# A two-stage residual kernel on one Trainium2 core: down bias moved in GpSimd's rounds, sort of samples cut in five, other rows for the last two samples, first x on ScalarE's queue

## Chip, core and metric

One core of one Trainium2 chip runs the program. The metric is the device time of one execution in microseconds. The kernel before takes 690.52 us, the median of three executions (690.28 to 690.83). The profiled execution took 691.89 us; its profile spans 690.1 us of that.

## What is computed

The reference, cut to what matters (32 samples of 128 rows and 512 columns, float32, 8 experts, hidden width 1024):

```python
# stage 0, cond_8 is (32, 8)
out = jnp.einsum('btc,oc->bto', x, W_base) + b_base
h = jnp.einsum('btc,erc->bter', x, As)                 # rank 16 for each of 8 experts
lora = jnp.einsum('bter,eor,be->bto', h, Bs, w)
x = x + out + lora * SCALING
# stage 1, one expert for each sample
expert = jnp.argmax(opcode_onehot, axis=-1)
up = jnp.einsum('bsd,bhd->bsh', x, W_up[expert]) + b_up[expert][:, None, :]
gate = jnp.einsum('bsd,bhd->bsh', x, W_gate[expert]) + b_gate[expert][:, None, :]
hidden = jax.nn.silu(up) * gate
x = x + jnp.einsum('bsh,bdh->bsd', hidden, W_down[expert]) + b_down[expert][:, None, :]
```

## The kernel before

**Splitting.** Every float32 product is made of three passes in a reduced format: high by high, high by low, low by high (`product`, lines 938 to 940). ScalarE writes the high part of an operand (an activation Copy), VectorE the low part (a subtraction, `subtract`, line 721). TensorE has 2880 such matmuls of 128x512 and, ahead of them, `WARM` matmuls on zeros.

**Stage 0** goes over 8 groups of 4 samples (`group`). In a group TensorE first makes the low-rank product (`low_part`), then the base product over four pieces k and four output blocks m, then adds the low-rank part; VectorE scales the low-rank result (line 759), ScalarE and VectorE split it (`low_hi`, `low_lo`), VectorE adds bias and residual (line 775) and transposes the result into `turned` (`turn`, line 748), which SyncE stores to `nat_scratch` (`store_turned`, four DMAs). ScalarE stores the result as `x1_scratch`. In the first group the weights `l0` and x arrive in pieces, all issued by SyncE: piece, x, piece, x. In groups 1 to 6 the first expert's weights (12 chunks of 512 KB) are loaded by SyncE, two in a group, and split by ScalarE and VectorE.

**Sort.** Samples are worked in order of their experts. VectorE computes that order, in some 60 small instructions on one partition, in the first group: `sort_samples` ahead of the low-rank scaling, `make_table` between the residual and `turn`. The table gives each sample's number, a word of flags, each run's expert and its first sample. `table_ready` releases SyncE's weight loads of stage 1, GpSimd and ScalarE.

**Stage 1** goes over the 32 sorted samples. Step s on TensorE is four quarters (up and gate of two halves, 48 matmuls) for sample s and then `down` (24 matmuls) for sample s-2. There is one split copy of an expert's 12 weight chunks (`w_hi`, `w_lo`); chunks 0 to 7 are up and gate, 8 to 11 are down. Where a new run (the samples of one expert) begins, chunks are split again as soon as TensorE has used the old ones. VectorE in step s: low part of chunks 5 to 7 if the run begins here, `seed_down(s-2)` (residual plus down bias into the accumulator, line 803), `hidden_low(s-2)`, low part of chunks 8 to 11 if sample s-2 begins a run, then `gated(s, 0)`, transposition, `x1_low(s+1)` and so on, in this order and behind each other's waits. ScalarE has the like order. `x1_low(s+1)` releases the first quarter of the next sample.

**GpSimd** does nothing but load the weights and biases of the later runs. Its loop over rounds r (line 387) is, in order: read the first sample of run r; if there is a run r+1: wait until the up and gate biases of run r have been used, `load_bias` for run r+1 (1 MB), chunks 0 to 7 of run r+1, each held back until its buffer has been split and until the chunk two before it has landed; then chunks 8 to 11 of run r; then `load_bias_down` of run r (256 KB), which `seed_down` of that run's first sample waits for.

**Tail.** After step 31 come `down(30)` and `down(31)` with nothing between. ScalarE's `hidden_high(30)` writes `hid_hi`, which `down(29)` still reads, so it waits for it; then `finish(29)` (line 524), then the high parts of the last run's chunks 8 to 11 (line 536). Here the runs begin at samples 0, 5, 9, 15, 21, 23, 25 and 30 (worked out from when GpSimd issues each run's bias): runs 4 and 5 (from 21 and 23) and run 7 (from 30) have two samples each.

## Time and profile before

| | before |
|---|---|
| median of 3 executions | 690.52 us |
| profiled execution / its span | 691.89 / 690.1 us |
| TensorE busy | 666.6 us, 97% |
| VectorE busy | 366.9 us, 53% |
| ScalarE busy | 300.4 us, 44% |
| GpSimd busy | 54.0 us, 8% |
| DMA | 146.49 MB, 212 GB/s over the span |

The span begins with the first instruction of the program and ends with the last store. An engine's busy time is what its instructions cover; a matmul's row lasts 0.39 us though the next starts 0.23 us after it, so TensorE's busy share can't tell how much a stall costs; the times at which its matmuls start can. "Idle before" in a row is the time in which the engine was idle ahead of that instruction, with what released it.

### The profile page before, as it was taken

The numbers are of one execution on the slowest core, as the hardware profiler recorded it, in microseconds if no ns is written. First come the engines' busy times: TensorE is split into PE (matmuls) and PEld (weight loads), VectorE is DVE, ScalarE is ACT, GpSimd is POOL, SyncE is SP. The second block draws the span as 40 slices with busy tenths as digits, with TensorE's granted clock in tenths as the row PEclk, the third lists the DMA queues.
The fourth block names the chain that finished last, engine by engine and source line by source line (L and its number), as shares of the span: only waits on it lengthen the run. The fifth ranks groups of instructions, "written<-read, shape, count | busy, mean of one in ns | idle before, by whom it ended". The sixth has DMA issues, their size and how long they took to land.

```text
span 690.1 us, 11250 instructions
## 1 busy us (share of the span) xinstructions
PE 666.6 (97%) x2891; PEld 545.9 (79%) x2891; DVE 366.9 (53%) x500; ACT 300.4 (44%) x432; POOL 54.0 (8%) x109
## 2 busy tenths in 40 slices
PE   8999999999999999999999999999999979699978
PEld 5777878878888888888888888888888768588866
DVE  5868586643337364636335544337477471535632
ACT  5114143323346356435336444346476542436422
POOL 0000000001002100110001110001111211100000
PEclk9999999999999999999999999999999999899997
DMA  8178888759767956893347873357889697663240
GB/s 275 62 220 262 289 293 267 220 151 302 257 206 254 268 178 214 253 302 128 106 160 227 246 254 119 119 173 250 250 293 299 232 322 248 205 205 107 98 146 31
DMA packets 78275, 146.49 MB, mean 212 GB/s; under 512 B 7089, under 2 KB 42930, under 8 KB 76338
## 3 DMA queue, kind: packets, MB, share of 16 engines
q1 hardware_dynamic: 59040, 82.86, 38.5%
q0 software_dynamic: 13888, 54.53, 24.2%
q10 hardware_dynamic: 5330, 8.93, 3.8%
q14 instruction: 14, 0.11, 0.1%
q8 instruction: 3, 0.05, 0.0%
HBM read 104.35 MB, written 41.94 MB: 212 GB/s over the span
## 4 chain that ended last, share of the span: by engine, by line
PE 66%; DMA 20%; DVE 5%; issue 4%; SPq 2%; POOLq 1%; ACT 1%; DVEq 0%; ACTq 0%; POOL 0%
PE bank L938 22%; PE bank L940 22%; PE bank L939 22%; DMA raw<-l_w 10%; DMA raw_late<-l_w 5%; DMA x_scratch<-xg 3%; DMA l_raw<-l_w 1%; DVE xg L775 1%; DMA nat_scratch<-turned 1%; SPq L242 1%; DMA bias<-l_b 1%; DVE turned L748 1%; DVE w_lo L721 1%; DVE x_lo L721 0%; POOLq L214 0%
## 5 line engine op out<-in xcount | busy, mean ns | idle before, releaser
L488 ACT ACTIVATE bank<-bias 128x512 f32 (+1 forms) x128 | 76.6, 599 | 112.8 <-DVE hidden L815 82.4
L938 PE MATMUL bank<-w_hi,hid_split 128*128 128x512 f32 x248 | 99.5, 401 | 13.8 <-DVE w_lo L721 13.8
L940 PE MATMUL bank<-w_hi,x_split_odd 128*128 128x512 f32 x264 | 102.7, 389 | 0.0
L938 PE MATMUL bank<-w_hi,x_split_even 128*128 128x512 f32 x264 | 102.7, 389 | 0.0
L939 PE MATMUL bank<-w_lo,x_split_even 128*128 128x512 f32 x264 | 102.7, 389 | 0.0
L938 PE MATMUL bank<-w_hi,x_split_odd 128*128 128x512 f32 x256 | 99.7, 389 | 1.2 <-DVE x_split_odd L721 1.2
L815 DVE TENSOR_TENSOR hidden<-bank,early 128x512 f32<-128x512 f32 x64 | 44.2, 690 | 105.0 <-PE bank L940 105.0
L939 PE MATMUL bank<-w_lo,x_split_odd 128*128 128x512 f32 x256 | 99.6, 389 | 0.0
L940 PE MATMUL bank<-w_hi,x_split_even 128*128 128x512 f32 x256 | 99.6, 389 | 0.0
L939 PE MATMUL bank<-w_lo,hid_split 128*128 128x512 f32 x248 | 99.0, 399 | 0.0
L940 PE MATMUL bank<-w_hi,hid_split 128*128 128x512 f32 x248 | 98.8, 399 | 0.0
L721 DVE TENSOR_TENSOR w_lo<-raw,w_hi 128x1024 fp32r<-128x1024 f32 x54 | 63.6, 1210 | 36.4 <-ACT w_hi L536 21.0
L504 ACT ACTIVATE hid_split<-late 128x1024 fp32r<-128x1024 f32 x31 | 32.9, 1062 | 108.3 <-PE bank L940 102.1
L938 PEld LDWEIGHTS bank<-w_hi,hid_split 128*128 128x128 f32 x248 | 48.2, 194 | 25.2 <-DVE w_lo L721 10.7
L803 DVE TENSOR_TENSOR bank<-row,bias 128x512 f32<-128x512 f32 x32 | 22.4, 699 | 79.9 <-DMA bias<-l_b 32.5
L938 PE MATMUL bank<-x_hi,l_hi 128*128 128x512 f32 x160 | 62.3, 390 | 0.8 <-DVE x_lo L721 0.8
L940 PE MATMUL bank<-x_hi,l_lo 128*128 128x512 f32 x160 | 62.3, 389 | 0.0
L939 PE MATMUL bank<-x_lo,l_hi 128*128 128x512 f32 x160 | 62.2, 389 | 0.0
L518 ACT ACTIVATE early<-bank 128x512 f32<-128x512 f32 x64 | 37.9, 592 | 52.1 <-PE bank L940 52.1
L829 DVE TENSOR_TENSOR hid_split<-late,hid_split 128x1024 fp32r<-128x1024 f32 x31 | 37.9, 1222 | 40.4 <-ACT hid_split L504 40.4
L939 PEld LDWEIGHTS bank<-w_lo,x_split_even 128*128 128x128 f32 x264 | 49.5, 188 | 10.4
L940 PEld LDWEIGHTS bank<-w_hi,x_split_odd 128*128 128x128 f32 x264 | 49.5, 188 | 10.3
(101 smaller groups left out, 869.4 us busy)
## 6 DMA issues: line engine op xcount, KB each, us to landing
raw<-l_w POOLq DMA_DIRECT2D x42, 512.0 KB, 4.7
raw_late<-l_w POOLq DMA_DIRECT2D x42, 512.0 KB, 5.3
late<-hid_scratch SPq DMA_DIRECT2D x124, 128.0 KB, 3.2
nat_scratch<-turned SPq DMA_DIRECT2D x32, 256.0 KB, 4.7
bias<-l_b POOLq DMA_DIRECT2D x8, 1024.0 KB, 5.9
row<-nat_scratch SPq DMA_DIRECT2D x32, 256.0 KB, 3.1
hid_scratch<-late SPq DMA_DIRECT2D x16, 512.0 KB, 3.6
hid_scratch<-late_odd SPq DMA_DIRECT2D x16, 512.0 KB, 2.7
```

Of the source, the lines that this page charges most:

```text
L242: sp.dma_start(nat_dram[bass.ds(g * GS, GS), :, :, i].rearrange("s j b n -> b (s j) n"), turned[i * QUAD:(i + 1) * QUAD, :].rearrange("b ( ...
L488: nc.scalar.activation(q_ps[q][:, :], bias[:, bass.ds((run % 2) * BIAS + q * N, N)], ACT.Copy).then_inc(q_seeded, 1)
L504: nc.scalar.activation(hid_hi[:, :].rearrange("p (k i a) -> p i k a", k=KH, i=NQ), hid_t[:, :].rearrange("p (i k a) -> p i k a", k=KH, i=N ...
L518: nc.scalar.activation(act_up[:, :], q_ps[2 * half][:, :], ACT.Silu).then_inc(silu_ready, 1)
L721: return nc.vector.tensor_tensor(lo, whole, hi.bitcast(F32), ALU.subtract)
L748: nc.vector.transpose(turned[:, sample].rearrange("p (j k a) -> p k j a", j=NQ, k=KD), xg[n][:, sample].rearrange("p (k j b) -> p k j b", ...
L803: nc.vector.tensor_tensor(d_ps[n][:, :].rearrange("t (k i a) -> t k i a", k=KD, i=NQ), resid[:, :].rearrange("t (i k a) -> t k i a", k=KD, ...
L815: nc.vector.tensor_tensor(hidden[:, :], q_ps[2 * half + 1][:, :], act_up[:, :], ALU.mult).then_inc(h_ready, 1)
L829: nc.vector.tensor_tensor(hid_lo[:, :].rearrange(by_quad, k=KH, i=NQ), hid_t[:, :].rearrange("p (i k a) -> p i k a", k=KH, i=NQ), hid_hi[: ...
L938: nc.tensor.matmul(dst, still_hi, moving_hi, start=first and not onto, stop=False, skip_group_check=onto)
L939: nc.tensor.matmul(dst, still_hi, moving_lo, start=False, stop=False, skip_group_check=onto)
L940: return nc.tensor.matmul(dst, still_lo, moving_hi, start=False, stop=last, skip_group_check=onto)
```

## The change

Seven parts.
1. GpSimd: in each round `load_bias_down` of run r moves from the end of the round to its head, ahead of the load of the next run's bias, and gets a wait for `h_ready` (the value of VectorE's `gated(start_before + 1, 0)`), since the place that it writes was read by `seed_down` up to then. The head of a round now reads three table entries in place of one; the one read of `start_before` in the middle goes.
2. VectorE: the sort is cut in five: `first_expert` after `turn` of group 0, `sort_samples`, `find_runs`, `make_words` and `make_run_table` after `turn` of groups 1 to 4. Its work rows `wide` move from the raw chunks to x1's place. `table_ready` is 1 after the first piece (an entry of its own, `T_FIRST`), 2 after the last.
3. SyncE: the first run's chunks wait for the first expert alone, after the store of group 0. The store of the last group's `turned` (four DMAs) goes behind the load of x1 for sample 2; VectorE's wait for that store in step 0 goes; GpSimd waits for it at chunk 4 only.
4. First group: the first x piece is issued by ScalarE ahead of its table load; the first `l0` piece is cut into 128 and 512 columns; the high and low parts are made in the order in which they arrive; TensorE starts the low-rank part of piece 0 with the high parts alone.
5. One warm matmul less.
6. Tail: the split hidden rows of samples 30 and 31 go to the place of the raw chunks, so that ScalarE's high part for sample 30 doesn't wait for `down(29)`, and nothing waits for the x splits' place.
7. VectorE: in the tail the low part for the last sample is made behind `seed_down(31)`.

```diff
-WARM = 11
+WARM = 10
...
-        wide = [place(f"wide{n}", B * E, offset=raw_at + 4 * n * B * E, parts=1) for n in range(2)]
+        wide = [place(f"wide{n}", B * E, offset=x1_0_at + 4 * n * B * E, parts=1) for n in range(2)]
...
+        tail_hi_0, tail_lo_0, tail_hi_1, tail_lo_1 = over(raw_at, "hid_tail", [H, H, H, H], F32R)
+        tail_hi, tail_lo = [tail_hi_0, tail_hi_1], [tail_lo_0, tail_lo_1]
...
+            if n < 2:
+                return slice(0, ER) if n == 0 else slice(ER, L0C)
+            return slice((n - 1) * L0C, min(n * L0C, L0W))
...
-            sp.dma_start(l0_raw[:, l0_piece(0)], l0_w[:, l0_piece(0)]).then_inc(l0_loaded[0], 16)
-            for k in range(KD):
-
+            def load_l0(n):
+                sp.dma_start(l0_raw[:, l0_piece(n)], l0_w[:, l0_piece(n)]).then_inc(l0_loaded[n], 16)
+
+            load_l0(0)
+            load_l0(1)
+            for k in range(1, KD):
                 sp.dma_start(xk(xg[0], k), xk(x_t[0], k)).then_inc(x_first[k], 16)
-                sp.dma_start(l0_raw[:, l0_piece(k + 1)], l0_w[:, l0_piece(k + 1)]).then_inc(l0_loaded[k + 1], 16)
+                load_l0(k + 1)
+            load_l0(KD + 1)
...
-            sp.wait_ge(table_ready, 1)
-            first = entry(sp, T_EXPERT, 0, E - 1)
-            for g in range(G):
+            for g in range(G - 1):
                 store_turned(g)
                 if g + XB < G:
                     load_x(g + XB, g % XB, g // XB + 1)
+                if g == 0:
+                    sp.wait_ge(table_ready, 1)
+                    first = entry(sp, T_FIRST, 0, E - 1)
...
-                if not ahead_ends:
+                if not ahead_ends and start != 0:
...
+            sp.wait_ge(table_ready, 2)
+            sp.wait_ge(x1_loaded[1], 16)
+            sp.wait_ge(x1_lo_ready, 1)
+            load_x1(2, 0)
+            store_turned(G - 1)
             sp.wait_ge(nat_stored, 16 * NQ * G)
...
-            first = entry(pool, T_EXPERT, 0, E - 1)
+            first = entry(pool, T_FIRST, 0, E - 1)
             load_bias(first, 0)
             load_bias_down(first, 0)
+            pool.wait_ge(table_ready, 2)
...
-                pool.wait_ge(nat_stored, 16 * NQ * G)
                 pool.wait_ge(x1_stored[2], 16 * 2)
                 pool.wait_ge(bias_loaded, 16)
                 for c in range(EARLY):
+                    if c == FIRST_RING:
+                        pool.wait_ge(nat_stored, 16 * NQ * G)
...
                     start = pool.value_load(table[0:1, bass.ds(r + T_START, 1)], min_val=1, max_val=B)
+                    start_before = pool.value_load(table[0:1, bass.ds(r + (T_START - 1), 1)], min_val=0, max_val=B)
+                    expert = entry(pool, T_EXPERT, r, E - 1)
+                    pool.wait_ge(h_ready, start_before * 2 + 3)
+                    pool.wait_ge(bias_down_loaded, r * 16)
+                    load_bias_down(expert, (r % 2) * BIAS)
                     with pool.If(runs > r + 1):
                         expert = entry(pool, T_EXPERT, r + 1, E - 1)
                         pool.wait_ge(q_seeded, start * 4)
...
-                    start_before = pool.value_load(table[0:1, bass.ds(r + (T_START - 1), 1)], min_val=0, max_val=B)
                     for c in range(UG, CHUNKS):
                         wait_converted(c, start_before)
                         if c >= UG + 2:
                             wait_landed(c - 2, r)
                         load_chunk(expert, c)
-                    pool.wait_ge(bias_down_loaded, r * 16)
-                    load_bias_down(expert, (r % 2) * BIAS)
...
+            act.dma_start(xk(xg[0], 0), xk(x_t[0], 0)).then_inc(x_first[0], 16)
             act.wait_ge(one_ready, 1)
...
+            l0_high(0)
             for k in range(KD):
-                l0_high(k)
                 act.wait_ge(x_first[k], 16)
                 x_high(0, 0, k)
-            l0_high(KD)
+                l0_high(k + 1)
+            l0_high(KD + 1)
...
+            act.wait_ge(table_ready, 2)
             act.dma_start(x1[0][:, :], x1_dram[0]).then_inc(x1_loaded[0], 16)
...
-            def last_hidden_high():
-
-                act.wait_ge(hid_loaded, B * 16 * NQ)
-                nc.scalar.activation(x1_split[0][:, :].rearrange("p (k i a) -> p i k a", k=KH, i=NQ),
-                                     last_hid_t[:, :].rearrange("p (i k a) -> p i k a", k=KH, i=NQ), ACT.Copy).then_inc(hid_hi_ready, 1)
+            def tail_hidden_high(s, n, turned_rows):
+
+                act.wait_ge(hid_loaded, s * 16 * NQ + 16 * NQ)
+                act.wait_ge(early_ready, B * EARLY)
+                nc.scalar.activation(tail_hi[n][:, :].rearrange("p (k i a) -> p i k a", k=KH, i=NQ),
+                                     turned_rows[:, :].rearrange("p (i k a) -> p i k a", k=KH, i=NQ), ACT.Copy).then_inc(hid_hi_ready, 1)
...
-            hidden_high(B - 2)
+            tail_hidden_high(B - 2, 0, hid_t)
             finish(B - 3, 1)
...
             last_down(B - 2)
-            last_hidden_high()
+            tail_hidden_high(B - 1, 1, last_hid_t)
...
-            def sort_samples():
+            def first_expert():
...
+                then(nc.vector.tensor_scalar(key[:, 0:1], first8, -1.0, float(E), ALU.mult, ALU.add))
+                then(nc.vector.tensor_copy(sort_rows_i[0:1, 2 * B:2 * B + 1], key[:, 0:1]))
+                nc.vector.tensor_single_scalar(table[0:1, T_FIRST:T_FIRST + 1], sort_rows_i[0:1, 2 * B:2 * B + 1], E - 1, ALU.bitwise_and)\
+                  .then_inc(table_ready, 1)
+
+            def sort_samples():
...
-            def make_table():
-
+            keys_i, behind_i = sort_rows_i[0:1, 2 * B:3 * B], sort_rows_i[0:1, 3 * B:4 * B]
+            behind, changed, run, shifted, after = ordered, key, other, spare, cond[0:1, 0:B]
+
+            def find_runs():
...
+            def make_words():
...
+            def make_run_table():
...
-                if first:
-                    sort_samples()
+            def group(g, n, weights=None, first=False, last=False, sorting=None):
+
                 dve.wait_ge(low_done, g + 1)
                 if not first:
@@ -775,24 +807,26 @@
                     nc.vector.scalar_tensor_tensor(xk(xg[n], m), base_ps[m][:, :].rearrange("p (s t) -> p s t", s=GS),
                                                    base_b[:, m:m + 1], xk(xg[n], m), ALU.add, ALU.add)\
                       .then_inc(x1_made, 1)
-                if first:
-                    make_table()
                 turn(g, n)
+                if sorting is not None:
+                    sorting()
...
+            group(0, 0, first=True, sorting=first_expert)
             for g in range(1, G - 1):
-                group(g, g % XB, weights=(2 * g - 2, 2 * g - 1))
+                group(g, g % XB, weights=(2 * g - 2, 2 * g - 1),
+                      sorting={1: sort_samples, 2: find_runs, 3: make_words, 4: make_run_table}.get(g))
...
-                    dve.wait_ge(nat_stored, 16 * NQ * G)
...
+                tail_hidden_low(s, n, hid_t if s < B - 1 else last_hid_t)
...
+                def first_low_part():
+                    into = low_ps[:, :].rearrange("p (s t) -> p s t", s=GS)
+                    pe.wait_ge(l0_hi_ready, 1)
+                    pe.wait_ge(x_hi_ready, 1)
+                    nc.tensor.matmul(into, l0_hi[:, 0:ER], xk(x_hi, 0), start=True, stop=False)
+                    pe.wait_ge(l0_lo_ready, 1)
+                    nc.tensor.matmul(into, l0_lo[:, 0:ER], xk(x_hi, 0), start=False, stop=False)
+                    pe.wait_ge(x_lo_ready, 1)
+                    nc.tensor.matmul(into, l0_hi[:, 0:ER], xk(x_lo, 0), start=False, stop=False)
...
-                    if first:
-                        pe.wait_ge(l0_lo_ready, k + 1)
+                    if first and k > 0:
                         pe.wait_ge(x_lo_ready, k + 1)
+                        pe.wait_ge(l0_lo_ready, k + 2)
                         low_part(k)
+                    elif first:
+                        first_low_part()
+                        pe.wait_ge(l0_lo_ready, 2)
...
-            down(B - 2, 0)
-            down(B - 1, 1, x1_split[0], x1_split[1])
+            down(B - 2, 0, tail_hi[0], tail_lo[0])
+            down(B - 1, 1, tail_hi[1], tail_lo[1])
```

## Rows read from the trace of the kernel before

**Rows 1.** The view of waits, TensorE: waited for, us in total, times, longest

```profile
PE bank L938 <- DVE w_lo L721: 13.8, 3, 5.8
```

**Rows 2.** Busy time by windows: stretch, length, TensorE busy (matmuls), others, PEclk, DMA share, GB/s

```profile
155.00:476.00 321.00, 321.00 (x1418) 265.79 (x1417) 151.79 (x180) 149.97 (x220) 28.53 (x54) 1.00 0.66 210
555.50:559.40 3.90, 3.88 (x10) 3.06 (x11) 3.90 (x4) 0.00 (x0) 0.53 (x1) 0.56 1.04 299
595.80:600.40 4.60, 4.55 (x11) 3.60 (x12) 4.57 (x5) 0.47 (x1) 1.05 (x2) 0.52 0.88 251
672.90:678.70 5.80, 5.77 (x14) 4.54 (x15) 5.03 (x5) 2.41 (x3) 0.00 (x0) 0.50 0.00 0
```

**Rows 3.** Timeline of the start: start us, us, engine, line, operation, idle before

```profile
5.67 0.63 ACT L423 ACTIVATE x_hi<-xg 128x512 fp32r<-128x512 f32 x1 [0.90 <-DMA xg<-x_t]
...
7.17 0.47 PE L938 MATMUL bank<-x_hi,l_hi 128*128 128x512 f32 x1 [0.78 <-DVE x_lo L721]
```

**Rows 4.** Timeline, TensorE and VectorE in groups 0 to 4 of stage 0

```profile
19.36 0.69 DVE L759 TENSOR_TENSOR low<-bank,lora_w 128x512 f32<-128x512 f32 x1
...
21.59 0.47 PE L938 MATMUL bank<-low_hi,l_hi 128*128 128x512 f32 x1 [0.54 <-DVE low_lo L721]
...
26.40 0.16 DVE L679 TENSOR_SCALAR sort_rows<-sort_rows 1x32 f32<-1x32 f32 x1
...
34.90 2.47 DVE L748 STREAM_TRANSPOSE turned<-xg 128x512 f32<-128x512 f32 x4
...
39.39 0.50 PE L938 MATMUL bank<-low_hi,l_hi 128*128 128x512 f32 x1 [1.23 <-DVE low_lo L721]
...
56.41 0.50 PE L938 MATMUL bank<-low_hi,l_hi 128*128 128x512 f32 x1 [0.40 <-DVE low_lo L721]
...
90.02 0.50 PE L938 MATMUL bank<-low_hi,l_hi 128*128 128x512 f32 x1 [0.68 <-DVE low_lo L721]
```

**Rows 5.** Timeline between stages, samples 0 and 1: ScalarE, VectorE, TensorE, SyncE's queue

```profile
151.06 0.63 ACT L483 ACTIVATE x_split_odd<-early 128x512 fp32r<-128x512 f32 x1 [1.04 <-DMA early<-x_scratch]
...
152.12 0.71 DVE L822 STREAM_TRANSPOSE late<-hidden 128x512 f32<-128x512 f32 x1 [3.95 <-DMA nat_scratch<-turned]
...
154.07 0.50 PE L938 MATMUL bank<-w_hi,x_split_odd 128*128 128x512 f32 x1 [1.19 <-DVE x_split_odd L721]
...
155.39 0.33 SPq L282 DMA_DIRECT2D hid_scratch<-late  x1
...
163.50 1.84 SPq L291 DMA_DIRECT2D late<-hid_scratch  x4
```

**Rows 6.** Timeline where runs 5 and 6 begin: down of samples 23 and 25

```profile
555.52 0.53 PE L938 MATMUL bank<-w_hi,hid_split 128*128 128x512 f32 x1 [4.04 <-DVE w_lo L721]
...
592.02 1.06 ACT L536 ACTIVATE w_hi<-raw_late 128x1024 fp32r<-128x1024 f32 x1 [1.69 <-DMA raw_late<-l_w]
...
592.83 0.70 DVE L803 TENSOR_TENSOR bank<-row,bias 128x512 f32<-128x512 f32 x1 [17.47 <-DMA bias<-l_b]
...
594.57 4.62 DVE L721 TENSOR_TENSOR w_lo<-raw_late,w_hi 128x1024 fp32r<-128x1024 f32 x4
...
595.85 0.79 PE L938 MATMUL bank<-w_hi,hid_split 128*128 128x512 f32 x1 [5.81 <-DVE w_lo L721]
...
601.41 0.69 DVE L721 TENSOR_TENSOR x_split_even<-x,x_split_even 128x512 fp32r<-128x512 f32 x1 [0.86 <-issue]
```

**Rows 7.** Chain that ended last, GpSimd's head of round 6: start, us, what

```profile
548.00 0.29 POOLq L389
...
548.76 0.28 POOLq L214
...
550.23 0.09 POOL bias L345
```

**Rows 8.** Timeline of the tail, ScalarE and TensorE

```profile
669.04 1.06 ACT L504 ACTIVATE hid_split<-late 128x1024 fp32r<-128x1024 f32 x1 [7.62 <-PE bank L940]
...
672.93 0.77 PE L938 MATMUL bank<-w_hi,hid_split 128*128 128x512 f32 x1 [3.99 <-DVE w_lo L721]
```

35 lines of the change are left out of this document (15 added, 20 removed).

## The prediction, made before the changed kernel ran

> **What bounds the kernel.** I read the windows first, for the pace of TensorE; then its waits; then, at each wait, the timeline of the engines that it hangs on; last the chain of waits around the two longest. From 155 to 476 us TensorE has no idle time, at 321.00/1418 = 0.2264 us for a matmul, granted clock 1.00 [rows 2]; I use 0.227. The 2880 matmuls at that pace are 654 us. So only what interrupts the row of matmuls can be won, some 36 us with both ends of the span. An interruption costs its idle time, plus 0.16 (a row lasts 0.39, its slot 0.23), plus about 0.1 for the first matmul after it. After the long ones there is more: 10, 11 and 14 matmuls take 3.90, 4.60 and 5.80 us, at a granted clock near half [rows 2], which at 0.227 each is 1.6, 2.1 and 2.6 us too much. After idle times of up to 1.23 us the clock stayed up.
>
> The interruptions: the start, first matmul at 7.17 [rows 3]; four before `low_lo` in groups 0, 1, 2 and 4 [rows 4]: 0.54, 1.23, 0.40 and 0.68 idle, that is 0.78, 1.50, 0.66 and 0.95, together 3.9; sample 1, 1.19 idle, 1.46 [rows 5]; and three on the low part of down weights, 13.8 us in the view of waits [rows 1]: at sample 23 4.04 idle, 5.8 with the slow matmuls; at sample 25 5.81, 8.1; at sample 30 3.99, 6.8 [rows 6, 8].
>
> **Start.** In front, x is issued second by SyncE and its split starts at 5.67; the low part follows at once and TensorE starts at 7.17, its base product three matmuls later, at 7.94. ScalarE can issue x 0.45 earlier, as first on its queue, so the high part starts near 5.2. TensorE then makes the low-rank part while the 512 columns are split: 5.2 + 0.6 (x high) + 0.6 (weights high) + 0.8 (weights low) = 7.2 to 7.3 for the base product. Gain 0.6. The next pieces must hold this pace; x and weights for k=1 come in by about 9.7 and are wanted at 10.0, so a gain of 0 is one end, 1.2 the other (x arrives alone, earlier).
> The Trainium skill speaks against a larger gain ("DMA: Bandwidth & Descriptors", "Issuing engines are not separate DMA queues"): copies started by different engines run on the same 16 DMA engines and interleave, and a second issuing engine saves only the issue time. By that rule the gain would be the 0.45 of issue alone.
>
> **Stage 0.** The sort in group 0 holds `low` back to 19.36, though its last product was ready at 18.3; without it `low_lo` is ready before TensorE asks. From 26.40 to 34.90 the table holds `turn` back and group 1's `low` with it [rows 4]. Now 3.2 us of `first_expert` (11 instructions of 0.2 to 0.45) come after `turn`, before group 1's `low` by some 4 us of slack. The chunk loads of SyncE, queued behind the table, go out near 31 in place of 42; groups 2 and 4 were late because VectorE's and ScalarE's weight splits waited for those chunks, and so `low` did. Both go. What is added to groups 1 to 4 is 2.9, 3.7, 1.6 and 3.3 us on VectorE, behind `turn`. VectorE's own work in a group is some 11.4 us of 16.3, and its `low_lo` must be ready 13.6 into the next group. With 3.7 more it is ready at 12.5, so the cover is 1.1 us; in group 4 about 1.5. Gone, this would cost its excess once. I take the whole 3.9, with 2.4 as the low end (one stall of the size of group 1's comes back).
>
> **Samples 0 and 1.** VectorE's transposition at 152.12 waited for the store of `turned`, and `x1_low(1)` stands behind it; its high part was made at 151.06 to 151.69 [rows 5]. With the wait gone x1's low part is made by 152.4, and TensorE, at 152.72, finds it. The gain is 1.46, at least 1.1. But the store's four DMAs now go out after x1 has landed, near 151, and SyncE waits for them to land, near 158. Behind that wait stand the load of the residual for sample 0, the store of its hidden rows (155.39 before) and their reload, which came 8.1 us later [rows 5]. The store moves to about 160, the reload to 165 to 168, the rows are split by 172 to 176, and TensorE wants them for `down(0)` at 174.5. I charge 0.5, between 0 and 1.6.
>
> **Down bias.** At sample 25 VectorE sat 17.47 us, to 592.83, until the bias had landed; it then had `seed_down`, `hidden_low` and four chunks to do in a row, 6.3 us [rows 6]. With the bias there a round earlier, these are done when their data comes, and the stall at sample 23 goes: its first chunk is split before 551.3, when TensorE wants it. A smaller wait takes its place: VectorE has the fourth chunk at about 554.6 and, 2.9 us later, x1's low part of sample 26 (601.41 + 0.69 - 599.19 in the other round), so 0.3 to 1.1 us are lost there. At sample 25 the weights themselves are late, as GpSimd's loads since 479 each follow the landing of an earlier one. So I follow the last chunk. Its high part started at 592.02 [rows 6]. GpSimd's head of a round gets longer: a table read is 0.76 (548.00 to 548.76), from read to issue it is 1.47 [rows 7]; two more reads and one more such issue, less the old bias issue, make 1.9; the read that goes in the middle gives 0.8 back. Over rounds 4 to 6 that is -0.8 + 1.9 - 0.8 + 1.9 - 0.8 = 1.5. So: 592.0 + 1.5 + 1.1 (high) + 1.2 (low) + 2.9 (to x1's low part) + 0.1 = 598.8 for the first matmul of sample 28. Before it was 595.85 + 24 x 0.227 + 2.1 = 603.4. Both stalls together: 4.6, not 13.9. The ends are 6.1 (no shift) and 1.5 (twice the shift, and the clock slow once more behind the gap). The new wait for `h_ready` asks for VectorE's half step 5.5 us into samples 22 and 24, about 498 and 530; GpSimd begins round 5 near 503 and round 6 at 548.00 [rows 7]. The wait holds nothing while that order lasts.
>
> **Tail.** ScalarE's high part of the hidden rows, 1.06 long, stands on the path at 669.04 [rows 8]; the rows were there by 660, so it moves under `down(29)`. `finish` and the chunks start 0.96 earlier, and TensorE goes on at 671.97, not 672.93. The slow matmuls behind it (2.6) I leave, as the idle time is still about 3.0 us and no row stands between 1.2 and 4.0. Gain 1.0, from 0.5 to 3.6. The low part for the last sample, now behind `seed_down(31)`, is ready at about 677, when `down(30)` at full clock would end; at the slow clock it has 2 us to spare.
>
> **One warm matmul less** costs and gives nothing if the clock is up when the first real one starts.
> The Trainium skill says ("TensorE: Matmul & The Clock Gate", "What's actually happening") that the throttled clock is the default and activity releases it; so less activity in front could leave real matmuls slow. That is the third rival.
>
> **Sum.** 0.6 + 3.9 + 1.46 - 0.5 + 4.6 + 1.0 = 11.1 us. The profiled execution would take 691.9 - 11.1 = 680.8; the median of the runs lies 1.4 below it, so the prediction is 690.5 - 11.1 = 679.4.
>
> **Rivals.**
> (1) The chunks set the end more than I think: each load follows a landing, so a later issue meets other traffic, and the slow clock comes back behind the gap at 25. Then the bias gives 1.5, and the time is 682.5. For it: 299 and 251 GB/s in the windows there [rows 2].
> (2) The shorter gap in the tail no longer brings the clock down: 2.6 more, 676.8. For it: 3.0 us idle in place of 4.0. Against: it's closer to 4.0 than to 1.2.
> (3) Slower than before: the clock isn't up when group 0 starts, with its gaps between single low-rank matmuls and one warm matmul less, and stays down. A slow matmul costs 5.80/14 - 0.227 = 0.19. To eat 11.1 us it takes 58 of them, nearly all 69 up to the end of group 0; the sign turns there, and all 69 take 13.1 and give 692.5, 2.0 slower than before. Rows 2 show 10 to 14 at most after a restart.
> (4) The stores moved behind x1 delay the hidden rows by more: 1.6 and a slow first step, 681.5.
> (5) The change doesn't do what it says in stage 0: the cut sort makes VectorE late in two groups, and 3.9 becomes 0.9: 682.4.
>
> **Chances.** Forecast 0.52, (1) 0.15, (2) 0.15, (3) 0.03, (4) 0.08, (5) 0.07. The range runs from 675.2 (tail at full clock and every term at its good end but one) to 684.0 ((1) with a part of (4) or (5)). This measurement can tell a change of about 0.2%, 1.4 us, from none. Faster by more than that 0.96, within 0.01, slower 0.03.
>
> **What would show it.** The first base matmul at 7.3; no idle time before `low_hi,l_hi` in any group; no wait of `seed_down` on a bias; first matmul of sample 28 some 4.6 us nearer to that of sample 21 than before; idle time at 25 about 3.7 with the last run's chunk landing as its cause; in the tail 3.0 idle. Wrong it would be if TensorE waits for `low_lo` again, if `down(0)` starts late by over 1 us, or if the loads of rounds 5 and 6 are late by more than 1.5.

## The result, and the profile after

The changed kernel takes 685.66 us, the median of 20 executions (680.15 to 696.63); the kernel before, executed in turn with it, 691.27 (687.86 to 695.1, 20 executions). The ratio is 0.9911, with a 95% interval of 0.9888 to 0.9933: faster by 6.2 us, 4.6 to 7.7. Ratios, here and below, leave out executions more than 1.5% above the fastest of their kernel: four of the changed kernel here, four of seven in e1, and one of the kernel before, at 2384 us, beside e13 and e14. The forecast was 11.1 us, the range 675.2 to 684.0, and the time lies above it. The profiled execution of the changed kernel was the slowest of all, 696.63 us with a span of 695.0, so its total can't be set against the 690.1 of before; its parts can, and further profiles of the same kernel and of relatives of it stand beside them below.

The view of waits of the changed kernel, TensorE (waited for, us in total, times, longest):

```profile
PE bank L969 <- DVE w_lo L755: 14.4, 4, 8.3
PE bank L969 <- DVE hid_split L863: 5.7, 1, 5.7
PE bank L969 <- DVE x_split_even L755: 2.8, 2, 1.4
```

`low_lo` and `x_split_odd`, which stand behind the waits of [rows 4] and [rows 5], are gone. `hid_split` is new, and the waits for down weights [rows 1] have not shrunk.

Timeline of TensorE after the change, all rows with 0.3 us or more of idle time from the first real matmul on (start us, us, operation, idle before):

```profile
6.74 0.76 PE L985 MATMUL bank<-x_hi,l_hi 128*128 128x512 f32 x1 [0.77 <-ACT x_hi L444]
...
177.66 0.79 PE L969 MATMUL bank<-w_hi,hid_split 128*128 128x512 f32 x1 [5.66 <-DVE hid_split L863]
...
561.35 0.50 PE L969 MATMUL bank<-w_hi,hid_split 128*128 128x512 f32 x1 [2.34 <-DVE w_lo L755]
...
564.43 0.49 PE L969 MATMUL bank<-w_hi,x_split_even 128*128 128x512 f32 x1 [1.41 <-DVE x_split_even L755]
...
600.26 0.80 PE L969 MATMUL bank<-w_hi,hid_split 128*128 128x512 f32 x1 [8.35 <-DVE w_lo L755]
...
609.91 0.49 PE L969 MATMUL bank<-w_hi,x_split_even 128*128 128x512 f32 x1 [1.41 <-DVE x_split_even L755]
...
678.95 0.47 PE L969 MATMUL bank<-w_hi,hid_tail 128*128 128x512 f32 x1 [3.45 <-DVE w_lo L755]
```

These answer to [rows 3] to [rows 6] and [rows 8]. No such wait is left between the start and 177 us. Then TensorE waits 5.66 us for the split hidden rows of sample 0; here the prediction had charged 0.5.

The same profile's windows behind the three longest stalls (stretch, length, TensorE busy (matmuls), the other engines, granted clock, DMA share, GB/s):

```profile
177.60:181.20 3.60, 3.54 (x9) 2.82 (x10) 3.12 (x5) 2.73 (x5) 0.00 (x0) 0.51 0.59 147
600.20:604.30 4.10, 4.04 (x10) 3.21 (x11) 2.02 (x3) 1.06 (x1) 0.58 (x2) 0.50 0.68 233
678.90:682.90 4.00, 3.96 (x11) 3.12 (x11) 4.00 (x5) 2.43 (x3) 0.00 (x0) 0.57 0.02 8
```

As before the change [rows 2], each long stall is followed by some ten matmuls at a granted clock of 0.50 to 0.57; behind the new one that adds 1.6 us (3.60 - 9 x 0.227).

Every kernel here has the same 2880 real matmuls in the same order, so the start of the n-th matmul can be set side by side in two profiles. The table gives stretches between such starts, in us, from the timelines: to group 1, the other groups, sample 0, samples 1 and 2 with `down(0)` (27.2 without a stall), samples 21 to 28, and from sample 31 to the last matmul.

| profile | to group 1 | groups 1 to 7 | sample 0 | to sample 3 | 21 to 28 | tail |
|---|---|---|---|---|---|---|
| before | 24.40 | 117.44 | 12.23 | 27.34 | 128.33 | 33.95 |
| changed | 24.96 | 114.24 | 10.88 | 34.76 | 131.31 | 32.30 |
| changed, second profile (e1) | 23.51 | 114.24 | 10.88 | 35.56 | 127.10 | 33.42 |
| forecast | 23.0 | 114.3 | 10.8 | 27.8 | 123.7 | 33.0 |

### The profile page after: what moved, and what is told of

Its sections match the earlier page's. It is cut to its first block, busy times and chain, and to the rows that moved or that the text cites. A ratio compares the mean times of both kernels' runs of the same rounds, so it can differ in the third digit from the quotient of the medians.

```text
span 695.0 us, 11292 instructions
## 1 busy us (share of the span) xinstructions
PE 666.5 (96%) x2890; PEld 546.3 (79%) x2890; DVE 367.3 (53%) x504; ACT 301.7 (43%) x433; POOL 54.0 (8%) x109
## 4 chain that ended last, share of the span: by engine, by line
PE 73%; DMA 19%; issue 3%; POOLq 1%; DVE 1%; SPq 1%; ACT 1%; DVEq 0%; ACTq 0%; POOL 0%
PE bank L969 24%; PE bank L970 24%; PE bank L971 24%; DMA raw<-l_w 8%; DMA raw_late<-l_w 6%; DMA nat_scratch<-turned 1%; DMA late<-hid_scratch 1%; DMA hid_scratch<-late 1%; DMA xg<-x_t 1%; POOLq L220 0%; DMA x_scratch<-xg 0%; DVE xg L807 0%; DVE w_lo L755 0%; DMA early<-x_scratch 0%; ACT w_hi L560 0%
## 5 line engine op out<-in xcount | busy, mean ns | idle before, releaser
L969 PE MATMUL bank<-w_hi,hid_split 128*128 128x512 f32 x240 | 95.5, 398 | 16.6 <-DVE w_lo L755 11.0
L969 PE MATMUL bank<-w_hi,x_split_even 128*128 128x512 f32 x256 | 99.8, 390 | 2.8 <-DVE x_split_even L755 2.8
L971 PE MATMUL bank<-w_hi,x_split_even 128*128 128x512 f32 x256 | 99.6, 389 | 0.0
L970 PE MATMUL bank<-w_lo,x_split_even 128*128 128x512 f32 x256 | 99.6, 389 | 0.0
L969 PE MATMUL bank<-w_hi,x_split_odd 128*128 128x512 f32 x256 | 99.6, 389 | 0.0
L971 PE MATMUL bank<-w_hi,x_split_odd 128*128 128x512 f32 x256 | 99.6, 389 | 0.0
L970 PE MATMUL bank<-w_lo,hid_split 128*128 128x512 f32 x240 | 94.8, 395 | 0.0
L971 PE MATMUL bank<-w_hi,hid_split 128*128 128x512 f32 x240 | 94.6, 394 | 0.0
L969 PEld LDWEIGHTS bank<-w_hi,hid_split 128*128 128x128 f32 x240 | 46.0, 192 | 27.8 <-DVE w_lo L755 12.2
L755 DVE TENSOR_TENSOR w_lo<-raw_late,w_hi 128x1024 fp32r<-128x1024 f32 x42 | 49.3, 1220 | 26.8 <-ACT w_hi L560 26.8
L969 PEld LDWEIGHTS bank<-w_hi,x_split_even 128*128 128x128 f32 x256 | 48.1, 188 | 13.6 <-issue 3.7
L971 PEld LDWEIGHTS bank<-w_hi,x_split_even 128*128 128x128 f32 x256 | 48.1, 188 | 10.0
```

The source lines that it names most:

```text
L755: return nc.vector.tensor_tensor(lo, whole, hi.bitcast(F32), ALU.subtract)
L969: nc.tensor.matmul(dst, still_hi, moving_hi, start=first and not onto, stop=False, skip_group_check=onto)
L970: nc.tensor.matmul(dst, still_hi, moving_lo, start=False, stop=False, skip_group_check=onto)
L971: return nc.tensor.matmul(dst, still_lo, moving_hi, start=False, stop=last, skip_group_check=onto)
```

## Experiments

Ratios are to the kernel before, executed on the same chip in turn with each kernel. Executions of one kernel spread over 3 to 16 us, so differences of under 2 us are read from the stretches above, not from the times.

**The changed kernel again (e1).** No edit.

> The changed kernel once more, unchanged, to see which of its stalls stay. In its first profile (span 695.0 us) sample 0's down products wait 5.66 us for the split hidden rows, and the first matmul of sample 28 comes 131.3 us after that of sample 21 (128.3 before). Theory A: both come from the change itself, the first from the stores of the last group that now go ahead of the hidden rows on SyncE. It expects the first stall again (4 to 7 us idle) in this profile. Rival B: they are a bad execution, since the runs spread from 680 to 697 us; it expects a first stall under 1 us and 124 us between samples 21 and 28, as the prediction had it. Time: 685 us, between 680 and 692.

Measured: ratio 0.984 (0.980 to 0.989), from three of its 7 executions only; the plain medians are 689.81 and, for the kernel before, 691.49. The 20 executions above are the better measure. The profile waits 5.57 us at the same place and has 11 slow matmuls behind it; samples 21 to 28 take 127.1, not 131.3. So the first stall belongs to the change, as theory A has it, and 4 us of the second stretch come and go from one execution to the next, which neither theory had. The stall is not a matter of a bad execution: the profile of e4, which has the same order of stores and loads and took 688.06 us, has it with 5.87 us.

SyncE's queue in this second profile:

```profile
146.62 3.89 SPq L252 DMA_DIRECT2D nat_scratch<-turned  x4
158.32 0.37 SPq L281 DMA_DIRECT2D row<-nat_scratch  x1
158.74 0.43 SPq L293 DMA_DIRECT2D hid_scratch<-late  x1
165.46 1.96 SPq L302 DMA_DIRECT2D late<-hid_scratch  x4
```

VectorE's low part of these rows starts at 174.64 there. The last group's four stores take from 146.6 to 158, and only then does the hidden rows' own store go out, though the rows were ready near 150.

**Hidden rows' store ahead of the wait (e2).** On the changed kernel:

```diff
             load_x1(2, 0)
             store_turned(G - 1)
-            sp.wait_ge(nat_stored, 16 * NQ * G)
...
                 if start == 0:
+                    store_turned_hidden(s, n)
+                    sp.wait_ge(nat_stored, 16 * NQ * G)
                     load_resid(0)
...
-                store_turned_hidden(s, n)
+                if start != 0:
+                    store_turned_hidden(s, n)
```

> The changed kernel, but SyncE issues the store of sample 0's hidden rows before it waits for the stores of the last group's transposed rows; only the residual load of sample 0 stays behind that wait. Theory A (the wait on SyncE's queue delays the hidden rows): their store is issued near 152 us in place of 160.5, the stall at sample 0's down products falls from 5.7 us idle to under 1, and the time falls by 4 to 7 us against the run above. Rival C (the DMA traffic of the 1 MB moved store and GpSimd's chunk loads slows the store and the reload, wherever they stand): the rows come at most 2 us earlier and the stall stays above 3 us.

Measured: 680.56 us (675.90 to 683.48), ratio 0.9845 (0.9813 to 0.9877).

```profile
146.61 3.26 SPq L252 DMA_DIRECT2D nat_scratch<-turned  x4
150.31 0.94 SPq L293 DMA_DIRECT2D hid_scratch<-late  x1
157.58 0.37 SPq L281 DMA_DIRECT2D row<-nat_scratch  x1
158.90 2.05 SPq L302 DMA_DIRECT2D late<-hid_scratch  x4
```

The store goes out at 150.31 and the reload 6.6 us earlier than in the profile before it; TensorE has no idle time there. Theory A holds. But the store now takes 8.6 us (150.31 to 158.90), not 6.7: the traffic matters too, and the rows are split 0.3 us ahead of need. The forecast for the time of the changed kernel, 679.4, is about what this one reaches. In time the gain doesn't show against e1, executed in turn with this kernel: the three executions kept there have the same ratio, while its plain median is 9.2 us higher. It shows against the 20 executions (0.9911, 0.9888 to 0.9933).

**The same kernel again (e5)**, as the base of e6, e7 and e8.

> The changed kernel with the hidden rows' store ahead of the wait, a second time, as the kernel that the next three differ from by one part each. Its first profile had no idle time of TensorE between 20 and 578 us, 119.5 us between the first matmuls of samples 21 and 28, and the split rows of sample 0 ready 0.3 us before TensorE wanted them. If the cover is really that thin, some execution shows a short wait at sample 0's down products (0 to 2 us). Time: 681, ratio to before 0.985.

Measured: 679.04 us (676.69 to 681.87), ratio 0.9822 (0.9797 to 0.9846). This profile has 2.86 us idle at sample 0's down products, more than the 0 to 2 that I expected: the cover was as thin as it looked.

```profile
172.72 0.79 PE L971 MATMUL bank<-w_hi,hid_split 128*128 128x512 f32 x1 [2.86 <-DVE hid_split L865]
```

**The bias part alone, on the kernel before (e3).** The new head of the round, nothing else:

```diff
                     start = pool.value_load(table[0:1, bass.ds(r + T_START, 1)], min_val=1, max_val=B)
+                    start_before = pool.value_load(table[0:1, bass.ds(r + (T_START - 1), 1)], min_val=0, max_val=B)
+                    expert = entry(pool, T_EXPERT, r, E - 1)
+                    pool.wait_ge(h_ready, start_before * 2 + 3)
+                    pool.wait_ge(bias_down_loaded, r * 16)
+                    load_bias_down(expert, (r % 2) * BIAS)
...
-                    pool.wait_ge(bias_down_loaded, r * 16)
-                    load_bias_down(expert, (r % 2) * BIAS)
```

> The kernel before with one part of the change alone: the down bias at the head of GpSimd's rounds, with its wait, and the table reads that go with it. Theory D (the weights' own DMA stream sets the end, and the longer head only shifts it): seed_down never waits for a bias, samples 21 to 28 take 124 to 126 us in place of 128.3, and the time is 3 to 5 us below the kernel before. Rival E (the move makes the stream itself slower, by bringing the 1 MB bias and the next chunks together with TensorE's and SyncE's earlier traffic): 128 to 132 us between samples 21 and 28, time within 1 us of before or slower by up to 3.

Measured: 687.74 us (683.38 to 692.26, 12 executions), ratio 0.9946 (0.9922 to 0.9969), 3.7 us less. Samples 21 to 28 take 123.93. Theory D: 124 to 126 and 3 to 5 us less were expected. VectorE in this profile, samples 23 and 25:

```profile
546.36 0.69 DVE L805 TENSOR_TENSOR bank<-row,bias 128x512 f32<-128x512 f32 x1
...
548.10 4.62 DVE L723 TENSOR_TENSOR w_lo<-raw_late,w_hi 128x1024 fp32r<-128x1024 f32 x4
...
575.09 0.70 DVE L805 TENSOR_TENSOR bank<-row,bias 128x512 f32<-128x512 f32 x1 [5.87 <-DMA row<-nat_scratch]
...
588.05 2.41 DVE L723 TENSOR_TENSOR w_lo<-raw_late,w_hi 128x1024 fp32r<-128x1024 f32 x2 [11.13 <-ACT w_hi L538]
...
592.55 1.23 DVE L723 TENSOR_TENSOR w_lo<-raw_late,w_hi 128x1024 fp32r<-128x1024 f32 x1 [2.08 <-ACT w_hi L538]
```

At 25 `seed_down` is done by 575.8, where it had sat 17.47 us for the bias [rows 6]; now the chunks themselves are what VectorE waits for, through ScalarE.

**The bias part undone (e6)**, on the kernel with the hidden rows first: the lines above the other way round.

> The run above with the down bias put back to the end of GpSimd's rounds, and its wait and the added table reads gone. Theory D (the bias wait was worth what the prediction said, 4.6 us, and the loads limit the rest): the two stalls before the down products of samples 23 and 25 come back with seed_down waiting for the bias, 127 to 130 us between samples 21 and 28, and the time is 3 to 6 us higher. Rival E (with TensorE earlier, the DMA stream alone sets the end, and the place of the bias matters by under 1.5 us): 122 to 124 us and a time within 1.5 us.

Measured: 684.59 us (682.36 to 688.18), ratio 0.9914 (0.9886 to 0.9943), 5.5 us above e5, the kernel that it differs from, executed in turn with it. Samples 21 to 28 take 127.57. `seed_down` waits for the bias again:

```profile
543.33 0.70 DVE L837 TENSOR_TENSOR bank<-row,bias 128x512 f32<-128x512 f32 x1 [2.53 <-DMA bias<-l_b]
...
586.04 0.70 DVE L837 TENSOR_TENSOR bank<-row,bias 128x512 f32<-128x512 f32 x1 [20.40 <-DMA bias<-l_b]
```

Rival E expected a difference of under 1.5 us and falls.

**The bias in the middle of the round (e7)**, ahead of chunks 8 to 11; the five lines at the head go, so the head is as short as before:

```diff
                     expert = entry(pool, T_EXPERT, r, E - 1)
+                    start_before = pool.value_load(table[0:1, bass.ds(r + (T_START - 1), 1)], min_val=0, max_val=B)
+                    pool.wait_ge(h_ready, start_before * 2 + 3)
+                    pool.wait_ge(bias_down_loaded, r * 16)
+                    load_bias_down(expert, (r % 2) * BIAS)
                     for c in range(UG, CHUNKS):
```

> The run above it with the down bias loaded in the middle of the round, ahead of chunks 8 to 11, where the expert and the run's first sample are read anyway, so that the head of a round is as short as before. Theory D (the longer head is what delays the stream, 1.4 us a round by GpSimd's issue times): the next run's bias is issued 2.3 us after the last chunk in place of 4.8, samples 21 to 28 take 1 to 3 us less than with the bias at the head, the time falls by as much. Rival E (the stream is limited by its transfers, which overlap): no difference beyond 1 us; or slower, as the 256 KB bias then stands in front of chunk 8.

Measured: 687.30 us (682.06 to 689.08), ratio 0.9929 (0.9902 to 0.9957): 8 us slower than with the bias at the head (e5, 679.04). Samples 21 to 28 take 129.55, not 121.57. ScalarE's high parts of run 5's down chunks wait for the transfers:

```profile
546.94 1.06 ACT L561 ACTIVATE w_hi<-raw_late 128x1024 fp32r<-128x1024 f32 x1 [4.25 <-DMA raw_late<-l_w]
548.76 1.06 ACT L561 ACTIVATE w_hi<-raw_late 128x1024 fp32r<-128x1024 f32 x1 [0.76 <-DMA raw_late<-l_w]
553.55 1.06 ACT L561 ACTIVATE w_hi<-raw_late 128x1024 fp32r<-128x1024 f32 x1 [3.74 <-DMA raw_late<-l_w]
555.66 1.06 ACT L561 ACTIVATE w_hi<-raw_late 128x1024 fp32r<-128x1024 f32 x1 [1.05 <-DMA raw_late<-l_w]
```

The chunks land later, and sample 23 stalls again. GpSimd issues the first two down chunks together and the third when the first has landed; here in e7 and then in e5:

```profile
540.28 1.21 POOL L357 DMA_DIRECT2D raw_late<-l_w  x2
547.54 0.53 POOL L357 DMA_DIRECT2D raw_late<-l_w  x1 [6.05 <-DMA raw_late<-l_w]
```

```profile
536.38 1.19 POOL L357 DMA_DIRECT2D raw_late<-l_w  x2 [7.47 <-issue]
541.27 0.53 POOL L357 DMA_DIRECT2D raw_late<-l_w  x1 [3.70 <-DMA raw_late<-l_w]
```

Behind the bias that is 7.3 us, without it 4.9, and the issue of the bias takes 0.7 more. The head is shorter, as expected: 2.7 us from the last chunk to the next run's bias, not 4.8. My reason for this run (a shorter head must win) falls: what stands directly in front of the awaited chunks costs more than the table reads. These terms make some 3 us in a round; how they add up to the 8 us is not followed through the rounds.

**The last group's rows stored at once (e8)**, with the hidden rows first:

```diff
+            store_turned(G - 1)
             for m, stores in enumerate((3, 4, 2)):
...
             load_x1(2, 0)
-            store_turned(G - 1)
```

> The changed kernel with the hidden rows first, and the last group's transposed rows stored at once, as before the change, in place of behind the load of x1 for sample 2; VectorE's wait for that store stays away. Theory H (moving the store was not needed: VectorE's wait was the whole of the 1.46 us at sample 1): sample 1 starts 10.9 us after sample 0, the store lands near 147, the reload of sample 0's hidden rows is earlier by 2 to 5 us, and the time is equal or 0 to 1 us lower. Rival I (the store takes the DMA engines from the load of x1 for sample 1): sample 1 starts 0.5 to 2 us later.

Measured: 680.73 us (674.77 to 682.39), ratio 0.9834 (0.9797 to 0.9871). Sample 0 takes 10.88 us, as with the stores behind the load of x1, so rival I falls; the hidden rows' low part starts at 163.83, in place of 168.84 and 171.24, 5.9 us before TensorE's down products at 169.71. The reload goes out at 155.28, 3.6 and 3.9 us earlier than in e2 and e5. The moved store brought nothing: removing VectorE's wait for it was the whole gain.

**Only GpSimd's loads held back (e9)**, on the changed kernel itself:

```diff
+                pool.wait_ge(nat_stored, 16 * NQ * G)
                 pool.wait_ge(x1_stored[2], 16 * 2)
...
-                    if c == FIRST_RING:
-                        pool.wait_ge(nat_stored, 16 * NQ * G)
```

> The changed kernel with one line of GpSimd's back: its first chunk for the second run waits for the last group's stored rows, as before the change, in place of chunk 4. SyncE's order stays as in the changed kernel. Theory A (the queue order on SyncE is the cause of the wait at sample 0's down products, some 8 us of delay of the hidden rows' store): the store of the rows lands perhaps 1 to 3 us earlier, since less runs beside it, but the idle time there stays at 3 us or more. Rival C (the wait is caused by GpSimd's chunk loads, which now start 5 us earlier and take the DMA engines): the idle time falls under 1 us.

Measured: 681.44 us (680.68 to 684.94), ratio 0.9871 (0.9832 to 0.991).

```profile
172.34 0.49 PE L968 MATMUL bank<-w_hi,hid_split 128*128 128x512 f32 x1 [1.92 <-DVE hid_split L862]
```

1.92 us idle, where three profiles with the loads free have 5.57, 5.66 and 5.87. The last group's stores land by 155.34, not 158.32. Neither theory is right alone: the queue order leaves 1.9 and the traffic of GpSimd's chunk loads makes 3.7 of it, by this one profile.

**Both (e13)**, the hidden rows first and the loads held:

> Both at once on the changed kernel: hidden rows' store ahead of the wait on SyncE, and GpSimd's first chunk held until the last group's rows have landed. If the two causes add (each takes away a part of the delay), the split rows of sample 0 are there 2 us or more before TensorE wants them, no idle time, and the time is 678 to 680. If the order alone was the cause, the rows come when they did with the order alone (0 to 2.9 us late), and the time is that of the fifth run, 679 to 681.

Measured: 679.57 us (677.93 to 684.80), ratio 0.986 (0.982 to 0.990). No idle time; the low part starts at 164.63, 5.4 us before TensorE's down products, so the causes add. All four combinations are measured: 5.7 us idle with neither, 0 to 2.9 with the order alone, 1.9 with the hold alone, none with both.

**At once and held (e14):**

> The kernel that stores the last group's rows at once (hidden rows first), with GpSimd's first chunk held until they have landed, as before the change. They land near 147, when x1 for sample 1 does too, so the hold costs GpSimd nothing; expected no idle time at sample 0's down products, sample 1 10.9 us after sample 0, and the same time as without the hold, 679 to 681, ratio 0.982 to 0.985. If the earlier chunk loads did harm there too, it is 1 to 2 us lower.

Measured: 678.95 us (677.70 to 680.22, 5 executions), ratio 0.983 (0.9795 to 0.9865). No idle time at sample 0's down products, and sample 1 comes 10.88 us after sample 0. It is the lowest median and the narrowest spread here, 12 us below the kernel before, but its interval covers that of e5 and overlaps that of e8.

**Sort in one piece in group 1 (e10)**, on the kernel with the hidden rows first:

```diff
-                      sorting={1: sort_samples, 2: find_runs, 3: make_words, 4: make_run_table}.get(g))
+                      sorting=sort_all if g == 1 else None)
```

> The changed kernel with the hidden rows first (the fifth run's kernel), and all four later pieces of the sort in group 1 in place of groups 1 to 4. The prediction gave VectorE 1.1 us of cover with 3.7 us more in a group. So with 11.5 us in group 1, low_lo of group 2 must be late: TensorE waits once, 5 to 8 us, ahead of the low-rank part of group 2, and nowhere else. If the cover were in truth over 8 us (rival), no wait shows and the cut in five was not needed once the sort was out of group 0.

Measured: 686.96 us (684.78 to 689.87), ratio 0.9948 (0.9925 to 0.9971). TensorE's only wait of 0.3 us or more in stage 0:

```profile
59.18 0.80 PE L977 MATMUL bank<-low_hi,l_hi 128*128 128x512 f32 x1 [5.89 <-DVE low_lo L763]
```

5.89 us, as forecast, and slow matmuls behind it: groups 1 to 7 take 123.26, not 114.24. Four pieces in one group are too many and one in a group is not; anything between was not tried.

**Tail undone (e11)**, on the same base: `hidden_high(B - 2)`, `last_hidden_high` and their VectorE parts as in the kernel before.

```diff
-            down(B - 2, 0, tail_hi[0], tail_lo[0])
-            down(B - 1, 1, tail_hi[1], tail_lo[1])
+            down(B - 2, 0)
+            down(B - 1, 1, x1_split[0], x1_split[1])
```

> The changed kernel with the hidden rows first, and the tail as before the change: the rows of sample 30 in their old place, split behind down(29). The prediction gave the tail part 1.0 us; the profiles of the changed kernel show 3.45 us idle there in place of 3.99, so 0.54. Expected: idle time 3.99 again, restart of TensorE 4.38 us after the last matmul of down(29) in place of 3.84; the time 0.5 to 1 us higher, which the runs can hardly tell. Rival: the clock after the shorter idle time comes back sooner (in six profiles 7 to 13 slow matmuls), then it is up to 2 us.

Measured: 679.23 us (678.85 to 681.78), ratio 0.9853 (0.9808 to 0.9898), no difference that the times can show. The idle time is 3.99 again and TensorE restarts 4.38 us after the last matmul of `down(29)`, 3.84 with the change. In the three profiles with the old tail the last stretch takes 33.95, 32.81 and 32.85 us, in 13 with the new one 32.03 to 33.42, mean 32.57, 0.6 less.

**Twelve warm matmuls (e4):**

```diff
-WARM = 10
+WARM = 12
```

> The changed kernel with 12 warm matmuls in place of 10. In the changed kernel's profile the first 10 or so real matmuls run 0.43 us apart, at half clock, up to 10.3 us, and the base product starts at 8.15 (7.94 before). Theory F (the clock is held back by the missing activity between the last warm matmul and the real ones): with 12, whose last ends near 6.8, the real ones run at 0.23 from the start, and group 1 begins near 23.4 in place of 24.96; 1.3 to 1.6 us. Rival G (the clock rises when it rises, whatever fills the time): the first products stay slow up to about 10.3, and group 1 begins within 0.3 us of 24.96.

Measured: 688.04 us (683.63 to 690.86), ratio 0.9932 (0.9905 to 0.996). Group 1 begins at 23.54, as in the second profile with ten (23.51). The first profile, at 24.96, had 7 slow matmuls at the start; none of the other profiles with ten warm ones had more than single ones. Theory F isn't borne out, and rival G's 24.96 doesn't come back either; the number of warm matmuls changes nothing that these profiles show.

**First x on SyncE's queue (e12)**, on the kernel with the hidden rows first:

```diff
-            act.dma_start(xk(xg[0], 0), xk(x_t[0], 0)).then_inc(x_first[0], 16)
...
             load_l0(0)
+            sp.dma_start(xk(xg[0], 0), xk(x_t[0], 0)).then_inc(x_first[0], 16)
             load_l0(1)
```

> The changed kernel with the hidden rows first, and the first piece of x issued by SyncE between the first two pieces of weights, in place of by ScalarE ahead of its table load. The prediction took 0.45 us for the earlier issue. In profiles of the changed kernel and of the one before, the first base matmul starts anywhere from 7.0 to 8.15 us, so the queue moves it by less than executions differ: expected 7.1 to 7.9, group 1 within 0.5 us of 22.8 to 23.5, and no difference in time that the runs can tell. Rival: x landing earlier matters, and it is 0.45 later or more in every row of the start.

Measured: 680.94 us (678.94 to 682.28), ratio 0.9868 (0.9822 to 0.9914). ScalarE's split of x, here and then in one of the 13 profiles with x on ScalarE's queue (e11):

```profile
4.78 0.63 ACT L446 ACTIVATE x_hi<-xg 128x512 fp32r<-128x512 f32 x1 [1.67 <-DMA xg<-x_t]
```

```profile
5.43 0.63 ACT L446 ACTIVATE x_hi<-xg 128x512 fp32r<-128x512 f32 x1 [1.81 <-DMA xg<-x_t]
```

In the 13 profiles this split starts between 5.00 and 5.96, so here, issued second, x is there sooner; but the later pieces are not (0.30 us idle at k=1), and group 1 begins at 23.29 against 23.22. The rival falls, and no gain from the queue shows, where the forecast had one.

## Why the forecast missed, step by step

**The step that failed** is in the part on samples 0 and 1: "I charge 0.5, between 0 and 1.6" for the store that is moved behind x1. The chain was named rightly, down to who waits for whom, and stood among the rivals as (4), and `down(0)` late by over 1 us was named as a sign of being wrong. The price of that rival, 1.6 and a slow first step, was too small as well. The size was wrong fifteenfold: 5.57 to 5.87 us idle in three profiles, and 7.4 to 8.7 us in the stretch to sample 3 with the slow matmuls that follow. Over the executions the part is worth less: the ratios 0.9911 for the changed kernel and 0.9845 and 0.9822 with the store mended make 4.6 to 6.2 us. The mended kernel itself still loses something there at times (31.89 to sample 3 in e5).

The durations were the fault. The forecast had 9 us from the issue of the four stores to that of the hidden rows' store (151 to 160), of which 7 for the stores. They are 12.5 and 12.1 us in the two profiles of the changed kernel (148.02 to 160.48, 146.62 to 158.74). From there to the split rows it had 12 to 16, in the middle 14; they are 16.9 and 17.1, and were 15.5 before the change (155.39 to 170.92), so this part was set too low by the profile of before already. Together that is some 6 us against a cover of 0.5.

For the stores the traffic is the cause. The 7 us come from the profile before, in which GpSimd's chunk loads began only after the stores had landed. The change itself lets these loads go as soon as x1 is there. GpSimd's first chunk load before and after the change:

```profile
152.74 1.13 POOL L339 DMA_DIRECT2D raw<-l_w  x2 [86.47 <-DVEq L876]
```

```profile
147.35 1.13 POOL L355 DMA_DIRECT2D raw<-l_w  x2 [82.48 <-DMA early<-x_scratch]
```

With the loads held again (e9) the stores take 8.8 (146.52 to 155.34) and the idle time is 1.92. The range of this term should have had an end with the transfers under full traffic; that GpSimd's wait for the stores moves to its chunk 4 stands in part 3 of the change.

**The other terms.**
- Start, 0.6: not shown. With the stall of 0.78 before `low_lo`, group 1 should begin at 23.0; it does between 22.82 and 23.54 in 12 of 13 profiles with the new start, 24.96 in the other, against 24.40 and 24.77 with the old one. So start and stall together bring about 1.2 on average in place of 1.4. The first base product starts at 7.01 to 8.15, mean 7.5, where 7.3 was forecast and 7.94 and 7.34 were measured with the old start. A gain from the earlier issue of x doesn't show: issued at 0.91 on ScalarE's queue, x is split from 5.00 to 5.96 on; issued at 1.35 or 1.36 on SyncE's, at 5.67 [rows 3] and 5.04 in the two profiles with the old start, at 4.78 in e12. The Trainium skill's rule, which the prediction set beside its own sum ("DMA: Bandwidth & Descriptors", "Issuing engines are not separate DMA queues"), allows a second issuing engine the saved issue time and no more. The traces agree in that no more came, and here even the 0.45 of issue is not to be seen.
- Stage 0, 3.9: right. Groups 1 to 7 take 114.23 to 114.24 in every profile with the cut sort, 3.20 less than before, where 3.11 were forecast for them.
- Sample 0, 1.46: right in effect, 1.35. The move of the store, part of the same edit, was not needed for it (e8).
- Down bias, 4.6: right on average. Samples 21 to 28 take 119.5 to 131.3 in 13 profiles with the bias at the head, mean 123.9; 128.33 and 127.57 with it at the end. Forecast 123.7. The wait for weights at sample 23 is gone in 12 of the 13 and is 2.34 us in the first profile of the changed kernel. That the mean meets the forecast is in part luck, as single profiles miss it by up to 7.6 us. In the times it is 3.7 us on the kernel before and 5.5 on the mended one. Two inner steps were off: the head grew by 1.4 us per round, not 1.9 (below), and the chunks' transfers vary by more than the 1.5 us of shift that I had worked out. In the first profile of the changed kernel the split of run 6's last chunk starts at 604.46, late by some 9 us against sample 21; no one cause was found for that.

GpSimd's head of round 5 in the changed kernel: last chunk of the old round, down bias, next run's bias.

```profile
504.85 0.53 POOL L355 DMA_DIRECT2D raw_late<-l_w  x1 [1.37 <-DMA raw_late<-l_w]
508.07 0.54 POOL L365 DMA_DIRECT2D bias<-l_b  x1 [2.69 <-issue]
509.68 0.53 POOL L361 DMA_DIRECT2D bias<-l_b  x1 [1.07 <-issue]
```

From chunk to next bias it is 4.83 us, where it was 3.44 (546.77 to 550.21 in the profile before).

- Tail, 1.0: 0.54 in idle time, 0.6 in the mean of the stretch. ScalarE's Copy of the rows went from the path, but the split of the weights now follows `finish` by 0.96, not by 0.48. That the branch and the table read in front of it take this time is my reading; no run separates them.

ScalarE in the tail before the change, behind the first line of [rows 8], and then after it:

```profile
670.00 0.58 ACT L524 ACTIVATE row<-bank 128x512 f32<-128x512 f32 x1
670.48 3.88 ACT L536 ACTIVATE w_hi<-raw_late 128x1024 fp32r<-128x1024 f32 x4
```

```profile
667.87 1.05 ACT L534 ACTIVATE hid_tail<-late 128x1024 fp32r<-128x1024 f32 x1
675.53 0.60 ACT L548 ACTIVATE row<-bank 128x512 f32<-128x512 f32 x1 [6.61 <-PE bank L971]
676.49 3.90 ACT L560 ACTIVATE w_hi<-raw_late 128x1024 fp32r<-128x1024 f32 x4 [0.36 <-issue]
```

- One warm matmul less, 0: nothing else was shown. Rival (3) didn't come about: at worst 7 slow matmuls stood in a row at the start.

The low end of the range, 675.2, is also not a sum of the stated ends: with every term at its good end but the start it is 674.8, but the bias 675.7.

So three of the six terms were right (stage 0, sample 0, the bias), the start's gain isn't shown, the tail's came to half, and one error of 5 us or more took the time out of the range. With that one wait mended, 679 to 681 us are measured where 679.4 was forecast, a forecast with 0.5 charged there and some 0.7 too much at the two ends; that the sums meet so closely is partly luck.

**What stays open:** why the stretch from sample 21 to 28 differs by up to 12 us between profiles of kernels that are alike there. The two highest, 131.3 and 127.1, belong to the two slowest profiled executions (696.63 and 692.89 us). The difference sits at the loads of run 6's down chunks, whose issue follows landings; what else was in flight was not taken apart.

## What to carry to other kernels

When a step is moved on a queue, price everything behind its new place with durations under the traffic of the changed program, not of the old one: the same edit had released the loads that made them longer. Removing a wait and moving the work that it waited for are two edits; here the first alone brought the whole gain, and the second, with a store that stood behind it on its queue and loads that ran beside it, cost some 5 us. A load that someone waits for had better have nothing in front of it on its queue: a small one placed a round earlier gained 4 to 5 us here, placed directly in front of awaited ones it cost 8 us against that.

## What the runs showed that was not expected

- A 256 KB load in front of four awaited chunks makes the kernel 8 us slower (687.30 against 679.04) than the same load at the head of the round, though the head then takes 2.1 us more (4.8 against 2.7).
- Work that starts earlier lengthened transfers that it has nothing to do with: the store of 512 KB of hidden rows had landed after 8.6 and 9.6 us beside the chunk loads (e2, e5), and after at most 5.0 with them held (149.93 to 154.97, e13).
- A first transfer issued 0.45 us earlier, from the other queue, was in use no earlier (5.00 to 5.96 in 13 profiles against 4.78, 5.04 and 5.67).
- The idle time doesn't tell alone whether the clock comes down. Of the waits at sample 0's down products, 1.91 us idle (e7) and 2.86 (e5) were followed by slow matmuls, 1.92 (e9) was not (7.2, 7.1 and 5.55 us for the 24 products); neither was 2.34 at sample 23 in the changed kernel. The tail's 3.45 was in every profile, as 3.99 had been, so rival (2) didn't come about.
